# Another home and another last step for the running maximum of an attention unit

### What does this kernel compute?

```python
x = x + xattn0(layernorm(x), ctx_1024, Wq, Wk, Wv, Wo, gq, gk)   # 16 heads of 128, this study
#   q = rmsnorm(x @ Wq, gq); k = rmsnorm(ctx @ Wk, gk); v = ctx @ Wv
#   attn = softmax(q k^T / sqrt(128)); out = (attn @ v) @ Wo
x = x + ffn0(layernorm(x))          # ternary weights
x = x + xattn1(layernorm(x), ctx_1024, mask, ...)   # 16 heads, 8 key heads
x = x + moe1(layernorm(x))
```

### Which lines change?

For the units 2 and 3 the running maximum lies in PSUM bank 1 instead of `macc`. The first fold of unit 2 waits until ScalarE has read the last key tile from that bank. In every unit the fold of the last pair (p = 5) is made of two operations of 224 columns instead of one of 448: the first writes the low half into `macc`, the second the high half into the running maximum; the last operation then folds the high half into `macc`'s low half. The transposes still read `macc` in SBUF.

```diff
--- before.py
+++ after.py
@@ -287,6 +287,12 @@
                 eng.wait_ge(sub_g, sub_count(u, c, True))
             else:
                 eng.wait_ge(sub_v, sub_count(u, c, False))
+
+        MACC_BANK = KEY_BANKS[1][1]
+
+        def running_max(u):
+
+            return bank(MACC_BANK)[0:KP, 0:2 * QG] if NG - LEAD <= u < NG else macc[:, :]
 
         AW = CD + 1
         averages = banks[0:2 * T, PV_BANKS[0]:PV_BANKS[1] + 1, 0:AW]
@@ -1337,11 +1343,16 @@
                     dve.wait_ge(mstep, PAIRS * u + p - 1)
                 else:
                     wait(dve, maccT, u)
-                s = S[:, u % 2, :, :].rearrange("p (r t) q -> p r (t q)", t=2)
-                dve.tensor_tensor(macc[:, :], s[:, 0, :] if p == 1 else macc[:, :], s[:, p, :], ALU.max).then_inc(mstep, 1)
-                if p == PAIRS - 1:
-                    dve.wait_ge(mstep, PAIRS * u + p)
-                    dve.tensor_tensor(macc[:, 0:QG], macc[:, 0:QG], macc[:, QG:], ALU.max).then_inc(mstep, 1)
+                s, r = S[:, u % 2, :, :].rearrange("p (r t) q -> p r (t q)", t=2), running_max(u)
+                if p < PAIRS - 1:
+                    if u == NG - LEAD and p == 1:
+                        dve.wait_ge(k_sq, NG * KT)
+                    dve.tensor_tensor(r, s[:, 0, :] if p == 1 else r, s[:, p, :], ALU.max).then_inc(mstep, 1)
+                    return
+                dve.tensor_tensor(macc[:, 0:QG], r[:, 0:QG], s[:, p, 0:QG], ALU.max)
+                dve.tensor_tensor(r[:, QG:], r[:, QG:], s[:, p, QG:], ALU.max).then_inc(mstep, 1)
+                dve.wait_ge(mstep, PAIRS * u + p)
+                dve.tensor_tensor(macc[:, 0:QG], r[:, QG:], macc[:, 0:QG], ALU.max).then_inc(mstep, 1)
 
             def max_column(u):
                 dve.wait_ge(maccT, u + 1)
```

### What did one profiled run look like?

The page is one execution under the profiler, slowest core; times in us unless marked ns, Lnnn a source line. Parts: engine busy times, 40 slices in busy tenths (PEclk is TensorE's granted clock), DMA queues, the critical chain, the costliest instruction groups (busy, mean ns, idle before and its releaser), DMA issues.

```text
span 235.0 us, 4510 instructions; the slowest of 8 cores (228.1 to 235.0 us)
## 1 busy us (share of the span) xinstructions
PE 180.8 (77%) x1817; PEld 146.6 (62%) x1817; DVE 173.0 (74%) x288; ACT 136.7 (58%) x250; POOL 115.8 (49%) x77
## 2 busy tenths in 40 slices
PE   6298788956788783975199769799488989699695
PEld 6155455734457683865178524688488878589495
DVE  2429899999979899499985678536863868854454
ACT  2477968744458899472026178328467697745052
POOL 2033697646477395299960400099404719063300
PEclk9769799999999999799769999679859999899999
DMA  3899976996000910000000000099500000000000
GB/s 51 279 225 306 279 177 200 336 260 231 3 0 4 400 45 0 0 3 0 0 1 3 1 1 3 0 300 386 240 0 0 3 0 3 0 1 3 0 3 13
DMA packets 6445, 22.09 MB, mean 94 GB/s; under 512 B 1317, under 2 KB 3353, under 8 KB 5401
## 3 DMA queue, kind: packets, MB, share of 16 engines
q1 hardware_dynamic: 6425, 21.81, 29.5%
HBM read 21.75 MB, written 0.06 MB: 93 GB/s over the span
## 4 chain that ended last, share of the span: by engine, by line
DVE 42%; PE 28%; issue 10%; ACT 8%; DMA 6%; SPq 3%; POOL 2%; POOLq 0%; DVEq 0%; ACTq 0%
DVE macc L1341 13%; PE banks L597 8%; DMA wq_sb<-wq 6%; DVE S L1325 5%; PE banks L568 4%; PE banks L499 4%; DVE S L1356 3%; DVE ssq L1295 3%; ACT S L983 2%; PE banks L524 2%; DVE macc L1344 2%; ACT S L1024 2%; PE banks L504 2%; DVE ff_region L1441 2%; POOL ff_region L435 2%
## 5 line engine op out<-in xcount | busy, mean ns | idle before, releaser
L597 PE MATMUL banks<-ctxN,S 125*112 125x129 f32 x384 | 57.4, 297 | 8.2 <-ACT S L983 8.2
L597 PEld LDWEIGHTS banks<-ctxN,S 125*112 125x112 f32 x384 | 50.3, 193 | 12.1 <-ACT S L983 11.1
L568 PE MATMUL banks<-qk,ctxT 128*125 128x224 f16 x288 | 36.8, 269 | 8.7 <-DVE S L1325 8.2
L524 PE MATMUL banks<-key_region,ctxT 128*125 128x512 f16 x144 | 37.9, 406 | 5.0 <-DVE ctxT L1544 4.3
L983 ACT ACTIVATE S<-S 125x672 f32<-125x672 f32 x32 | 24.0, 761 | 24.6 <-DVE S L1356 24.4
L568 PEld LDWEIGHTS banks<-qk,ctxT 128*125 128x125 f16 x288 | 30.5, 141 | 12.4 <-DVE S L1325 10.8
L1341 DVE TENSOR_TENSOR macc<-macc,S 125x448 f32<-125x448 f32 x32 | 28.9, 902 | 5.0 <-ACT S L1024 4.3
L524 PEld LDWEIGHTS banks<-key_region,ctxT 128*125 128x125 f16 x144 | 20.0, 146 | 16.6 <-DVE key_region L1421 4.7
L1356 DVE TENSOR_TENSOR S<-S,banks 125x672 f32<-125x672 f32 x26 | 21.8, 847 | 3.0 <-PE banks L499 1.5
L420 POOL TENSOR_TENSOR key_region<-key_region,gu_hi_sb 128x1760 f16<-128x1760 f32 x4 | 14.0, 3530 | 18.7 <-ACT gu_hi_sb L955 18.7
L1024 ACT ACTIVATE S<-banks,mbias 125x224 f32<-125x224 f32 x48 | 18.2, 455 | 7.8 <-PE banks L568 7.7
(11 more groups left out here) (195 smaller groups left out, 379.9 us busy)
## 6 DMA issues: line engine op xcount, KB each, us to landing
wq_sb<-wq SPq DMA_DIRECT2D x8, 512.0 KB, 15.1
key_region<-gu SPq DMA_DIRECT2D x2, 1760.0 KB, 15.5
vo_region<-wo SPq DMA_DIRECT2D x1, 2048.0 KB, 13.1
key_region<-wo SPq DMA_DIRECT2D x1, 2048.0 KB, 9.8
ff_region<-wd SPq DMA_DIRECT2D x1, 1664.0 KB, 8.2
key_region<-wk SPq DMA_DIRECT2D x4, 256.0 KB, 12.3
key_region<-wkt SPq DMA_DIRECT2D x2, 512.0 KB, 13.8
ff_region<-fct SPq DMA_DIRECT2D x1, 1024.0 KB, 18.8
```

The source lines that it names most:

```text
L524: mm = pe.matmul(b[0:KP, :], ctxT16[:, lc, t * KP:(t + 1) * KP], wk16[:, lw, g * HG * HD:(g + 1) * HG * HD], start=(n == 0), stop=(n == 2))
L568: mm = pe.matmul(b[0:KP, j * QG:(j + 1) * QG], ctxT16[:, lc, t * KP:(t + 1) * KP], qk16[:, lq, c], start=(n == 0), stop=(n == 2))
L597: mm = pe.matmul(averages[:, j, :], S[:, u % 2, t, j * 2 * T:(j + 1) * 2 * T], ctxN[:, t, :], start=(t == 0), stop=(t == KT - 1))
```

### How fast was the old version?

| | |
|---|---|
| median of 3 runs | 237.03 us (236.52 to 237.46) |
| profiled execution: its own time, its span | 236.81 us, 235.0 us |
| spans of the 8 cores | 228.1 to 235.0 us |
| busy on the slowest core: PE, DVE, ACT, POOL | 180.8, 173.0, 136.7, 115.8 us |
| chain that ended last: DVE, PE, issue, ACT, DMA | 42%, 28%, 10%, 8%, 6% |
| of that chain: L1341, L1325, L1356, L1344 | 13%, 5%, 3%, 2% |

### What did the forecast say?

VectorE, waiting for GpSimd in folds between SBUF tiles, was taken to bound the touched stretch. Savings of 5.8 (unit 3) + 0.3 (unit 2) - 0.5 (split) = 5.6 us from 237.0 gave 231.4 us, between 229.2 and 234.0.

### Did it help?

Run time went down by 3.7%.

The changed kernel takes 227.48 us, median of 4 runs (226.98 to 229.70), against 237.25 us for the kernel before on the same chips (236.52 to 238.61). The medians differ by 9.8 us. The ratio is 0.963, 95% interval 0.957 to 0.968, which is about 8.8 us less; some executions of every version are longer by a few per cent, most of them with a lower granted clock on one half of the chip, and the ratios are formed without them. The forecast was 231.4 us, between 229.2 and 234.0.

A forecast was written before the change was run, and what follows sets the result against it.

The forecast's parts named there:

- The main cause: Folds of units 2 and 3: all-SBUF operands wait for GpSimd; reading the maximum from PSUM, a fold runs at its own length.
- The step that failed: Sum after unit 3: what follows waits for this chain and moves with it, 5.8 + 0.3 - 0.5 = 5.6 us less.
- 0.3 for unit 2: Unit 2: folds save about 1.8 us, but key norm steps then wait for GpSimd instead; 0.3 us counted.
- 0.5 for the split: Last fold of all eight units: about 0.08 us added in each, 0.5 us beyond what unit 3's sum holds.
- the folds themselves: Unit 3's folds: 4.6 us against 10.5, first fold still about 1.65 us; 5.8 us less, all on the path.
- The two halves: Unit 3's last 448-column fold, split into two 224-column operations: estimated at 0.30 and 0.42 us.
- the threshold operation: Unit 3, among the folds: still waits for GpSimd, moving the sum by up to 1.9 us either way.
- the three key norm steps: Unit 2, after the folds: chained SBUF steps meet GpSimd earlier and wait for it, leaving 0.3 of 1.8 us saved.
- a final fold of 0.39 us: Unit 3's final 224-column fold: 0.39 us, against 2.19 us before the change.

### Why was the prediction right about the cause and too small in size?

**The main cause** is that VectorE no longer waits for GpSimd in the folds of units 2 and 3, the third and fourth of the first attention. From unit 2's column maximum (the reduction behind its last fold) to unit 3's, a median core needed 25.2 us before and 16.9 after. The fold of 448 columns took 0.93 to 1.90 us from SBUF beside a working GpSimd in unit 3 of core 1 (the slowest before), and 0.63 us once its maximum was read from PSUM. That PSUM is not faster by itself shows when GpSimd's weight splits are cut to 8 columns: the folds, left in SBUF, took 0.62 to 0.70 us in both units, and the kernel 226.35 us against 237.73; with that cut the changed kernel took 225.68 us, no visible further gain. The stage took 16.8 us with the cut, but that it equals the 16.9 of the change is partly chance: other waits for GpSimd were gone as well, and the subtraction behind unit 2's column maximum came 5.6 us after it, against 3.8 in the changed kernel. The Trainium skill says, on the page "SBUF — State Buffer" in the section "Who interferes with whom", that a VectorE instruction with two SBUF inputs contends with a GpSimd instruction that reads SBUF and that one with at most one such input, outside certain fast modes, does not. The folds agree: with the maximum read from PSUM one took 0.63 us beside a working GpSimd, with both inputs in SBUF and the output in PSUM still 1.67 us.

**The step that failed** is that every other wait in the same stretch, and TensorE's clock behind it, was left as it was. The forecast took 5.6 us off: 5.8 for the folds of unit 3, 0.3 for unit 2, less 0.5 for the split. The ratio measured gives about 8.8 us. The terms follow one by one, on core 1 where no other is named.

**Right: the folds themselves.** The forecast priced unit 3's saving at 5.8 us. The stretches from fold to fold shrank by 1.58 us (second and third fold), 1.29 us (fourth) and 2.99 us (last step, 4.11 to 1.12 us from its start to the end of the final fold), 5.9 us together. The first fold, forecast to keep about 1.65 us, took 1.67 on this core; on the others it took 0.63 to 1.66, 0.63 where it got ahead of GpSimd's operation. The two halves, estimated at 0.30 and 0.42 us, took 0.39 each.

**Wrong: the threshold operation counted as zero.** Between the third and the fourth fold stands a small operation that computes the ternary thresholds. The forecast let it "move the sum by up to 1.9 us either way" and put nothing into the sum. With the folds no longer delayed, it came at another moment of GpSimd's operation and took 0.65 us in place of 1.91; on all eight cores after the change it took 0.65 or 0.66. That saved 1.3 us more. With GpSimd nearly idle it takes 0.18 us.

**Wrong: left out, the wide comparison behind unit 3's last fold.** It stands between that fold and the column maximum, and it waited for GpSimd too: 1.28 us with GpSimd nearly idle, 2.84 before; after the change 2.1 on five cores and 3.2 on three, where it got longer. On core 1 this gave 0.8 us.

**Wrong: left out, TensorE's clock.** TensorE waited 7.03 us for the last fold of unit 3 and then ran at 1.2 GHz; after the change the wait is 1.13 us and it runs on at 2.4 GHz. The stage that follows unit 3's column maximum fell from 16.6 to 16.0 us; before, it took 16.0 us on the two cores whose clock had risen again soonest and 16.3 to 17.3 on the others. With dummy matmuls in the waits of the kernel before, that stage fell to 16.0 us and the way from unit 2's column maximum to the next subtraction from 4.2 to 2.7 us, so the link between the wait and the slower work is shown. What it is worth in the whole is not: that kernel took 236.35 us beside 237.70, within the noise. In the changed kernel the gain is about 0.4 us after unit 2 (4.2 to 3.8 us in the median; 0.5 on core 1) and 0.6 us after unit 3; that the first of these is the clock's is not shown by itself, as seven cores still fell to 1.2 GHz there. The Trainium skill, on the page "TensorE: Matmul & The Clock Gate" in the section "What's actually happening", gives 1.2 GHz for the idle array and 2.4 GHz for the busy one; the granted clock here agrees, 0.50 behind the long wait and 1.00 behind the short one.

**Mis-sized, with its waits misread: unit 2.** It was given 0.3 us: 1.8 saved in its folds, nearly all of it taken back by the three key norm steps, which would now meet GpSimd. On core 1, from which this was read, those steps already waited before (2.55 us, then 2.20), and it was the first fold that now waited (0.63, then 1.67 us), so the folds, the final one with them, fell only from 5.4 to 4.7 us. On the six cores whose steps had not waited, the folds took 7.4 us before, and the steps 0.6; after the change all cores had either 4.7 us of folds and 2.2 of steps or 3.7 and 3.1. Folds and steps together took 8.0 us on every core before and 6.8 to 6.9 after, and the stage fell by 1.4 us in the median.

**Right: the split costs little where nothing contends.** It was priced at 0.08 us a unit. From unit 0's to unit 1's column maximum the median moved from 14.88 to 14.95 us, and between units 5 and 6, in the second attention, from 12.50 to 12.56. The sum also counted on a final fold of 0.39 us in unit 3, and it is the split that makes it so: with the bank but the last fold whole, the final fold has both inputs in SBUF and took 1.91 us on five cores (0.94 to 0.95 on three), and the kernel took 230.99 us (228.25 to 232.62). The split without the bank brought no gain: 240.18 us (237.46 to 241.72) beside 237.73 (236.20 to 240.17).

For core 1 the stage from unit 2's column maximum to unit 3's adds up: 0.51 (ahead of the first fold, where the clock acts) + 1.58 + 1.29 + 2.99 (folds) + 1.26 (threshold) + 0.77 (comparison) = 8.40 us, of 25.25 to 16.85. The forecast held the 5.9 us of the folds in this, and none of the other 2.5.

### What carries over to other kernels?

When the same VectorE operation takes 0.6 us in one place and 0.9 to 1.9 us in another, look at what GpSimd does at that moment and where the operation's inputs lie; one input from a free PSUM bank can take the wait away without moving any work, as it did for the folds here. Price the removal of such waits over the whole stretch, not only over the operations that were edited: other operations shift against GpSimd's, and TensorE can come out of a shorter wait at another clock (1.00 after 1.13 us here, 0.50 after 7.03). When an operation is split or rewritten, see whether a part is left with two inputs in SBUF while GpSimd works.

### What did the runs show of the hardware that was not expected?

- The wait goes both ways. GpSimd's four 512-column operations in unit 3 took 7.60 us before and 6.85 us once the folds read from PSUM, on the same core; in unit 2, 8.09 and 6.84 us.
- An operation with a single two-column SBUF input (the threshold) waits for GpSimd as well, 1.91 us against 0.18 with GpSimd nearly idle, and so does the wide comparison, 2.84 against 1.28. Both are TENSOR_SCALAR operations with one tensor as input; two tensors in SBUF are not needed there.
- The three short chained steps of the key norm do not each wait in turn. After the change they took 1.78, 0.21 and 0.21 us on core 1, and 0.82, 2.05 and 0.21 us on core 3: at most two of them waited, and in this unit never the third. In the unit before it, where GpSimd's operations stand differently, it was the third that took 1.21 us, in both kernels.
